# Scores of two batches by VectorE row sums instead of TensorE transposes and products

## The diff under test

For the third and fourth batch (`DOTS`) the context is no longer transposed, copied and multiplied on TensorE. A DMA puts W (256 numbers) onto all 128 partitions, and `dots` makes for each tile two row sums of products on VectorE, eight instructions for a batch, and then one that adds the bias. The spreading transposes stay. The copy of the second batch's transposed context goes from VectorE to ScalarE. The affine of the second tile goes from GpSimd to VectorE and those of the seventh and eighth from GpSimd to ScalarE; the weights' absolute sums, conversions and evacuations are shared out anew; and the orders of all five queues are new (those of VectorE and TensorE are shown up to the first products; the later orders, and those of GpSimd, ScalarE and the DMA queue, are left out).

```diff
-    AFFINE_ACT = [3, 5, 6, 7]
-    AFFINE_DVE = []
+    AFFINE_ACT = [3, 4, 5, 6, 7]
+    AFFINE_DVE = [1]
...
-    ABS_ACT = [[(0, 0, 3), (2, 6, 8), (3, 10, 11)], [(0, 0, 3), (2, 6, 9)], [(1, 1, 2), (2, 2, 3), (3, 3, 4)]]
-    ABS_DVE = [[(1, 3, 5), (1, 5, 6), (2, 8, 9), (3, 9, 10)], [(1, 3, 6), (3, 9, 11)], [(0, 0, 1)]]
+    ABS_ACT = [[(0, 0, 3), (2, 8, 9), (3, 9, 10), (3, 10, 11)], [(0, 0, 3), (1, 3, 6), (3, 9, 11)], [(1, 1, 2), (2, 2, 3), (3, 3, 4)]]
+    ABS_DVE = [[(1, 3, 5), (1, 5, 6), (2, 6, 8)], [(2, 6, 9)], [(0, 0, 1)]]
...
-    CONV_DVE = [[0, 3], [0, 2, 4], []]
-    CONV_POOL = [[1, 2, 4, 5], [1, 3, 5], [0, 1, 2, 3]]
-    OUT_DVE = [[3], [4]]
-    OUT_ACT = [[0, 1, 2, 4, 5], [0, 1, 2, 3, 5]]
+    CONV_DVE = [[0, 5], [1, 2, 3], []]
+    CONV_POOL = [[1, 2, 3, 4], [0, 4, 5], [0, 1, 2, 3]]
+    DOTS = [2, 3]
+    OUT_DVE = [[0], [2, 3]]
+    OUT_ACT = [[1, 2, 3, 4, 5], [0, 1, 4, 5]]
...
+        s_dot = sb("s_dot", [P, T, 2])
...
+        w_wide = hqT[:, HT - 1, 0:4, :].rearrange("p k c -> p (k c)").bitcast(F32)
...
-                    pool.wait_ge(ct_ps, B)
+                    pool.wait_ge(scores_sb, B)
...
         @block.scalar
...
+            act.dma_start(w_wide[:, :], W.broadcast_to([P, 2 * DC])).then_inc(wide_in, 16)
...
+            def dots(n):
+                dve.wait_ge(wide_in, 16)
+                dve.wait_ge(ctx_ld[n], 16)
+                dve.wait_ge(spread_sb, 1)
+                if n >= OUTS:
+                    dve.wait_ge(scores_ps, n - OUTS + 1)
+                spare = out_ring[:, n % OUTS, :].bitcast(F16).rearrange("p (t u d) -> p t u d", t=TB, u=2)
+                for k in range(TB):
+                    for u in range(2):
+                        v.scalar_tensor_tensor(out=spare[:, k, u, :], in0=ctx_sb[:, n, k, :], scalar=0.5,
+                                               in1=w_wide[:, u * DC:(u + 1) * DC], op0=ALU.mult, op1=ALU.mult,
+                                               accum_out=s_dot[:, n * TB + k, u:u + 1]).then_inc(dotted, 1)
+                dve.wait_ge(dotted, 2 * TB * (DOTS.index(n) + 1))
+                v.tensor_scalar(s_half[:, n * TB:(n + 1) * TB, :], s_dot[:, n * TB:(n + 1) * TB, :], b_quarter[:, 0:1], 1.0,
+                                ALU.add, ALU.mult).then_inc(scores_sb, 1)
...
+            def affine_x(i):
+                dve.wait_ge(slopes, SGROUP[i] + 1)
+                dve.wait_ge(icepts, UNIT[i] + 1)
+                v.tensor_scalar(c_all[:, i, 0:D], c_all[:, i, 0:D], slope[:, i:i + 1], icept[:, i:i + 1], ALU.mult,
+                                ALU.add).then_inc(affine_dve, 1)
...
         @block.vector
...
             ctx_out(0)
             spread_out()
-            half_scores(0)
             stats_x(0)
             gate_factors()
+            half_scores(0)
             sum_w(0, 0)
             sum_w(0, 1)
+            intercept(0)
             sum_w(0, 2)
-            intercept(0)
-            sum_w(0, 3)
             make_x(0)
+            stats_x(1)
+            max_x(0)
             scale_w(0)
+            conv_w(0, 0)
             weight_factor(0)
-            conv_w(0, 0)
-            stats_x(1)
-            ctx_out(1)
-            max_x(0)
+            conv_w(0, 5)
+            intercept(1)
+            affine_x(1)
+            make_x(1)
+            half_scores(1)
+            max_x(1)
             sum_w(1, 0)
-            conv_w(0, 3)
-            half_scores(1)
-            intercept(1)
-            sum_w(1, 1)
+            evac_w(0, 0)
             stats_x(2)
-            evac_w(0, 3)
-            make_x(1)
+            dots(2)
             scale_w(1)
+            sum_w(2, 0)
+            conv_w(1, 1)
+            conv_w(1, 2)
+            conv_w(1, 3)
+            evac_w(1, 2)
             intercept(2)
-            max_x(1)
-            conv_w(1, 0)
-            conv_w(1, 2)
-            conv_w(1, 4)
+            evac_w(1, 3)
+            stats_x(3)
+            stats_x(4)
+            dots(3)
+            make_x(2)
             weight_factor(1)
-            sum_w(2, 0)
-            stats_x(3)
-            scale_w(2)
-            stats_x(4)
-            half_scores(2)
-            evac_w(1, 4)
-            make_x(2)
             max_x(2)
             hidden(0)
+            intercept(3)
+            scale_w(2)
             stats_x(5)
+            hidden(1)
...
             def spread_scores(n):
...
+                if n in DOTS:
+                    pe.wait_ge(sj_sb, n)
...
         @block.tensor
...
             turn_ctx(1)
+            scores(1, "sums", 1)
             turn_w(0, 0)
             turn_w(0, 1)
-            scores(1, "sums", 1)
+            turn_x(0, "scores", 2)
+            spread_scores(1)
             turn_w(0, 2)
+            sum_w(1, "x", 1)
             turn_w(0, 3)
-            spread_scores(1)
-            turn_x(0, "scores", 2)
             turn_w(0, 4)
             turn_w(0, 5)
-            turn_ctx(2)
-            sum_w(1, "x", 1)
-            gate_product(0)
-            turn_x(1, "sums", 2)
             turn_w(1, 0)
             turn_w(1, 1)
             turn_w(1, 2)
-            sum_w(2, "x", 2)
             turn_w(1, 3)
-            scores(2, "sums", 3)
+            gate_product(0)
             turn_w(1, 4)
             turn_w(1, 5)
             spread_scores(2)
+            turn_x(1, "sums", 2)
             up_product(0)
-            turn_ctx(3)
             gate_product(1)
+            spread_scores(3)
+            sum_w(2, "x", 2)
             up_product(1)
-            scores(3, "scores", 3)
             gate_product(2)
-            spread_scores(3)
             up_product(2)
```

More of the change, by code:

```diff
@@ L193, in flamingo_gated_ffn @@
         row_in = sem("row_in")
+        wide_in = sem("wide_in")
+        dotted = sem("dotted")
         ctx_ld = [sem(f"ctx_ld{i}") for i in range(B)]
@@ L340, in _ @@
             turn_x(2)
+            turn_x(3)
             turn_w3(0)
-            turn_x(3)
+            turn_x(4)
             turn_w3(1)
-            turn_x(4)
+            turn_x(5)
+            turn_h(0)
             turn_w3(2)
-            turn_x(5)
+            turn_x(6)
             turn_w3(3)
-            turn_h(0)
+            turn_x(7)
             turn_h(1)
-            turn_x(6)
-            turn_x(7)
             turn_h(2)
             turn_h(3)
-            store(0)
             turn_x(8)
             turn_h(4)
+            store(0)
             turn_x(9)
             turn_h(5)
+            store(1)
             turn_x(10)
-            store(1)
+            store(2)
             turn_h(6)
-            store(2)
+            turn_h(7)
+            store(3)
             turn_x(11)
-            store(3)
             store(4)
+            turn_h(8)
+            store(5)
+            turn_h(9)
             turn_x(12)
-            turn_h(7)
-            store(5)
-            turn_h(8)
+            store(6)
+            turn_h(10)
             turn_x(13)
             turn_x(14)
-            turn_h(9)
-            store(6)
-            turn_h(10)
             store(7)
             turn_x(15)
+            turn_h(11)
             store(8)
-            turn_h(11)
             turn_h(12)
+            turn_h(13)
             store(9)
-            turn_h(13)
             store(10)
@@ L528, in _ @@
             affine_x(0)
+            slopes_x(1)
             conv_w(0, 1)
             conv_w(0, 2)
-            slopes_x(1)
+            quant_x(0)
             step_x(0)
-            quant_x(0)
+            quant_x(1)
+            conv_w(0, 3)
             conv_w(0, 4)
-            conv_w(0, 5)
-            affine_x(1)
+            conv_w(1, 0)
             slopes_x(2)
-            mean_x(0)
-            conv_w(1, 1)
-            quant_x(1)
-            dequant_up(0)
-            affine_x(2)
@@ L543, in _ @@
[L543 to L546, removed]
+            step_x(1)
+            dequant_gate(0)
+            conv_w(1, 4)
+            conv_w(1, 5)
+            affine_x(2)
+            affine_x(3)
+            dequant_up(0)
+            slopes_x(3)
+            quant_x(2)
+            hidden_floors()
+            dequant_x(1)
+            quant_x(3)
             conv_w(2, 0)
-            hidden_floors()
-            step_x(1)
             conv_w(2, 1)
-            quant_x(2)
@@ L552, in _ @@
-            slopes_x(3)
-            dequant_x(1)
             step_x(2)
-            quant_x(3)
             dequant_x(2)
             conv_w(2, 2)
-            affine_x(6)
+            mean_x(0)
             quant_x(4)
             quant_x(5)
+            step_x(3)
+            dequant_x(3)
             conv_w(2, 3)
-            step_x(3)
-            affine_x(7)
             quant_h(0)
-            dequant_x(3)
+            quant_x(6)
+            step_x(4)
+            quant_x(7)
+            dequant_x(4)
@@ L566, in _ @@
+            quant_h(1)
+            dequant_h(0)
             slopes_x(4)
-            quant_h(1)
-            quant_x(6)
             mean_x(1)
-            quant_x(7)
-            dequant_h(0)
```

(241 more changed lines are left out.)

## The program it belongs to

```python
def xattn(x, adj, W, b):              # x: ctx (4, 512, 128); adj: layernorm of x (4, 512, 512)
    si = einsum('bnd,d->bn', x, W[0, :128])
    sj = einsum('bnd,d->bn', x, W[0, 128:])
    return 0.6 * sigmoid(si[:, :, None] + sj[:, None, :] + b[0]) + 0.4 * adj

def bitlinear(x, w):                  # rmsnorm, then int8-like rows and ternary weights
    xn = rmsnorm(x)
    xq = clip(round(xn * s), -128, 127) / s        # s = 127 / max |xn| of the row
    wq = clip(round(w / m), -1, 1) * m             # m = mean |w| of the whole matrix
    return xq @ wq.T

x = x + tanh(g_xattn) * xattn(ctx, layernorm(x), W, b)
h = layernorm(x)
h = silu(bitlinear(h, w1)) * bitlinear(h, w2)      # w1, w2: (1408, 512)
out = x + tanh(g_ffn) * bitlinear(h, w3)           # w3: (512, 1408)
```

## Where the time went without the edit

| | |
|---|---|
| median of 2 runs | 158.83 us (158.63 to 159.03) |
| the profiled execution | 159.01 us, its span 157.2 us |
| TensorE matmul busy | 138.6 us (88% of the span) |
| VectorE busy | 116.7 us (74%) |
| ScalarE busy | 109.2 us (69%) |
| GpSimd busy | 100.1 us (64%) |
| chain that ended last | PE 76%, POOL 10%, DMA 7%, issue 2% |
| granted TensorE clock, mean | 0.985 |

### One profiled run, no edit

The page is one execution under the profiler, slowest core; times in us unless marked ns, Lnnn a source line. Parts: engine busy times, 40 slices in busy tenths (PEclk is TensorE's granted clock), DMA queues, the critical chain, the costliest instruction groups (busy, mean ns, idle before and its releaser), DMA issues.

```text
span 157.2 us, 2423 instructions
## 1 busy us (share of the span) xinstructions
PE 138.6 (88%) x743; PEld 76.1 (48%) x743; DVE 116.7 (74%) x177; ACT 109.2 (69%) x176; POOL 100.1 (64%) x156
## 2 busy tenths in 40 slices
PE   0941898559999999999999999999999999999991
PEld 0821686149546455444444444444444444444540
DVE  0248888698888779999998669398993698439531
ACT  3067997996985979978889744736887873551350
POOL 3031889968784893473997599627995597891020
PEclk9999999996999999999999999999999999999998
DMA  5999999998019369146185622711840079949513
GB/s 142 305 390 395 408 402 413 387 375 310 19 38 169 80 130 179 27 98 93 36 192 117 133 73 53 210 62 33 190 94 6 17 176 207 223 117 182 170 70 130
DMA packets 45237, 26.94 MB, mean 171 GB/s; under 512 B 35751, under 2 KB 37800, under 8 KB 45224
## 3 DMA queue, kind: packets, MB, share of 16 engines
q1 hardware_dynamic: 45216, 26.78, 62.0%
q10 hardware_dynamic: 8, 0.00, 0.0%
HBM read 13.89 MB, written 4.19 MB: 115 GB/s over the span
## 4 chain that ended last, share of the span: by engine, by line
PE 76%; POOL 10%; DMA 7%; issue 2%; SPq 1%; DVE 1%; ACT 0%; POOLq 0%; ACTq 0%; DVEq 0%
PE ps L1234 47%; PE ps L1268 24%; DMA raw_room<-in_L_ffn_w_dram 7%; POOL raw_room L495 4%; POOL raw L495 2%; PE ps L1176 1%; PE ps L1221 1%; POOL xq L480 1%; POOL c_all L441 1%; SPq L283 1%; POOL ln_r L426 1%; PE ps L1183 1%; POOL ln_ve L425 1%; POOL rnorm L450 1%; DVE out_ring L1031 0%
## 5 line engine op out<-in xcount | busy, mean ns | idle before, releaser
L1234 PE MATMUL ps<-w2T,xqT 128*128 128x512 f16 (+1 forms) x192 | 40.9, 363 | 0.0
L1234 PE MATMUL ps<-w1T,xqT 128*128 128x512 f16 (+1 forms) x192 | 40.6, 361 | 0.0
L1268 PE MATMUL ps<-w3T,hqT 128*128 128x512 f16 x176 | 40.1, 379 | 0.0
L994 DVE SCALAR_TENSOR_TENSOR raw<-ps,deq,raw_room 128x1408 f32<-128x1408 f32 x16 | 26.9, 1684 | 12.6 <-PE ps L1234 9.2
L697 ACT ACTIVATE raw_room<-ps,deq 128x1408 f32<-128x1408 f32 x16 | 22.9, 1433 | 15.1 <-PE ps L1234 13.6
L1234 PEld LDWEIGHTS ps<-w2T,xqT 128*128 128x128 f16 x192 | 18.7, 98 | 20.2 <-issue 0.4
L1234 PEld LDWEIGHTS ps<-w1T,xqT 128*128 128x128 f16 x192 | 18.8, 99 | 19.4 <-issue 0.2
L1268 PEld LDWEIGHTS ps<-w3T,hqT 128*128 128x128 f16 x176 | 17.2, 98 | 19.3
L1001 DVE TENSOR_REDUCE h_top<-raw 128x1 f32<-128x1409 f32 x16 | 25.7, 1608 | 0.1
L507 POOL TENSOR_SCALAR hq<-raw,h_scale 128x1408 f16<-128x1408 f32 x15 | 21.7, 1449 | 1.3 <-DMA hqT<-hq 0.8
L708 ACT ACTIVATE junk<-raw 128x1410 f16<-128x1410 f32 x16 | 21.9, 1370 | 0.1
(11 more groups left out here) (97 smaller groups left out, 176.5 us busy)
## 6 DMA issues: line engine op xcount, KB each, us to landing
c_all<-in_x_dram SPq DMA_DIRECT2D x16, 256.0 KB, 9.6
out_dram<-out_ring SPq DMA_DIRECT2D x16, 256.0 KB, 2.3
raw<-in_L_ffn_w_dram SPq DMA_DIRECT2D x4, 704.0 KB, 11.2
raw_room<-in_L_ffn_w_dram SPq DMA_DIRECT2D x3, 768.0 KB, 8.8
raw<-in_L_ffn_w_dram SPq DMA_DIRECT2D x3, 768.0 KB, 11.4
hq<-in_ctx_dram SPq DMA_DIRECT2D x4, 256.0 KB, 9.9
raw_room<-in_L_ffn_w_dram SPq DMA_DIRECT2D x1, 512.0 KB, 11.0
raw<-in_L_ffn_w_dram SPq DMA_DIRECT2D x1, 512.0 KB, 10.6
```

The costliest lines, as they stand in the source:

```text
L994: v.scalar_tensor_tensor(out=hid[:, t % HS, 0:H], in0=ps_up[:, 0:H], scalar=deq[:, 1, t:t + 1], in1=gate[:, t % GATES, :], op0=ALU.mult, o ...
L1234: last = m.matmul(bank[:, lo:hi], xqT[:, i % XT, k, :], wT[w][:, k, lo:hi], start=(k == 0), stop=(k == KD - 1))
L1268: last = m.matmul(ps_y[t % 2], hqT[:, t % HT, k, :], w3T[:, :, k, :], start=(k == 0), stop=(k == KH - 1))
```

## Expected

The end was taken to be set by TensorE's unbroken stretch from 39.60 us: its start, its work and its staying unbroken. 158.8 - 0.8 (work in it) - 1.6 (idle time before it) = 156.4 us, range 153.6 to 159.4.

## Timing with the edit

Slower: a run takes 0.66% more time than it did.

| | before | after |
|---|---|---|
| median | 158.96 us (42 runs) | 159.48 us (43 runs) |
| profiled execution | 159.01 us, span 157.2 us | 159.17 us, span 157.3 us |
| TensorE matmul busy | 138.6 us | 136.5 us |
| VectorE busy | 116.7 us | 123.8 us |
| ScalarE busy | 109.2 us | 109.5 us |

The ratio after to before is 1.0066, 95% interval 1.0046 to 1.0085: slower by a little, about 1.0 us, where 1.5% faster was forecast. TensorE lost 2.1 us of busy time and the time did not fall.

What follows compares the result with a forecast made beforehand.

Steps and rivals of the forecast that it cites:

- the unbroken TensorE stretch: TensorE from 39.60 to 154.00 us, practically without idle time; its beginning, work and staying unbroken were said to set the end.
- takes 1.23 us out of it: In the unbroken stretch: fourth batch's transposes (0.44 us) and score products (0.79 us) go; 0.8 us net of work that may enter.
- a VectorE product of 128 elements: On VectorE: about 0.25 to 0.35 us each, 16 together 4 to 5.6 us, half ahead of the second weight's scale.
- TensorE's 6.39 us of idle time before the stretch: Window from 14.30 to 39.60 us: of this idle time some 1.6 us was expected to go.
- 1.18 us as score products: Before the unbroken stretch: the third batch's score products leave the last piece of the chain, 1.18 us.
- 0.4 us by the orders: Before the unbroken stretch: the new orders were to remove 0.4 us of TensorE's idle time.
- what VectorE gives up: On VectorE: two weight sums and one context copy, about 2.5 us by estimate, set against the 16 new products.
- TensorE's second sum ahead of waits for conversions: Before the unbroken stretch: the new order puts the second weight's sum on TensorE ahead of waits for conversions.
- The way to the other side that was named: Products delay second scale and first hidden tile by 5.6 us; stretch begins late with holes: 162.0 us; over 2% slower 0.11.

## Review

### Why the prediction was wrong

The main cause: in the new orders, moving the scores to VectorE costs 2.6 us more than it gives, and the new orders and shares, which by themselves gain 2.1 us, hide most of it. With the scores of the two batches back on TensorE and everything else of the change kept, the kernel took 156.77 us; the changed kernel took 159.38 us and the kernel before 158.90 us on the same chip. The cost of the swap depends on the orders: with the swap alone, in the old orders, the kernel took 166.33 us against 157.67 us, as TensorE waited 4.24 and 1.84 us for VectorE's products and ran at half its clock from the first of these waits to about 46 us.

Point by point:

- Forecast: the unbroken TensorE stretch (39.60 to 154.00 us) sets the end, and the change takes 1.23 us out of it. The work went as said. But the stretch did not stay unbroken: it got 0.98 us of holes between 39.60 and 51.06 us, waiting for the first up product's weight, the first hidden tile and the third tile's x.
- Forecast: a VectorE product of 128 elements is about 0.25 to 0.35 us, 16 of them 4 to 5.6 us. Right: eight take 1.94 us and the instruction behind them 0.23 us, 4.3 us for both batches.
- Forecast: of TensorE's 6.39 us of idle time before the stretch some 1.6 us go, 1.18 us as score products and 0.4 us by the orders. This is the step that failed. The idle time rose to 7.67 us and the first up product started 0.51 us later. The forecast took the products to run beside the weights' conversions, paid for by what VectorE gives up. In the trace they stand in the way of the conversions: TensorE's sum for the second weight was through at 26.74 us, 0.4 us earlier than before, but VectorE made the scale only at 30.19 us (27.60 us before), as it had the statistics of two tiles and eight products to do first. That is 2.6 us later, and the score products taken off TensorE were worth 1.18 us. Besides, the 1.18 us are busy time and not idle time, and they were read where TensorE ran mostly at half its clock; eight like them took 0.79 us at full clock.
- Not in the sum at all: the DMA that puts W on every partition. It reads the same kilobyte 128 times at the head of the load. With it the loads ran at 262 GB/s from 6 to 8 us (356 before) and ScalarE's first sum began at 10.30 us instead of 9.20. Given 128 different kilobytes to fetch (rows of x in W's place), the kernel took 158.19 us instead of 159.38. So about 1.2 us of the 2.6 us is this DMA. With the DMA of W behind the loads of the second weight the time was 1.0023 of the kernel before instead of 1.0066, and the second scale came 1.9 us earlier. The Trainium skill, "DMA: Bandwidth & Descriptors", section "Issuing engines are not separate DMA queues", says that DMAs issued from SyncE and ScalarE run on the same DMA engines. The trace is in line with it, since a DMA issued by ScalarE slowed SyncE's loads.
- The rest of the 2.6 us, about 1.4 us, is put down to VectorE's time ahead of the scale and the hidden tile that TensorE wants. The traces show that time (2.2 us ahead of the scale, as much again ahead of the hidden tile); no run took it away by itself. With W's DMA behind the loads and the first eight products behind the second scale the kernel took 157.64 us, 0.9 us above the kernel with the scores on TensorE, at four runs each and with spreads that overlap (156.68 to 158.36 and 156.43 to 157.00 us). How much of the 1.4 us is the products' place and how much their sum stays open.
- Forecast: the new orders bring TensorE's second sum ahead of waits for conversions. The side was right, and the size was under-rated: 0.4 us of the forecast was given to the orders, and they gain 2.1 us (the third up product starts at 48.95 us instead of 50.90).
- The way to the other side that was named: it ends at 162.0 us if the products delay the second weight's scale and the first hidden tile. They did, but the time is not 162.0 us: the orders paid for most of it. The measured 159.48 us lies 0.1 us above the range.

Last, the clock, of which the prediction said nothing. In the kernel before, TensorE was busy 3.0 us of the 7 us from 29 to 36 us, and then the granted clock fell to 0.50 (1.2 GHz) from about 36.6 to 40 us:

```profile
36.00:38.00 2.00, 2.00 (x20) 2.00 (x18) 1.75 (x7) 1.60 (x2) 2.00 (x4) 0.65 1.05 383
38.00:40.00 2.00, 2.00 (x13) 1.48 (x12) 1.64 (x2) 1.22 (x4) 0.82 (x3) 0.50 0.33 121
```

All that TensorE did there is on the chain that ended last, without a hole (start, length, what; the last line is four transposes like those of the second, at full clock):

```profile
37.45 1.30 PE ps L1221 x12
38.75 0.85 PE ps L1183 x4
39.60 2.65 PE ps L1234 x12
...
50.63 0.44 PE ps L1183 x4
```

The eight score products took 1.18 us here and 0.79 us at full clock, the twelve transposes of the weight 1.30 us (0.67 us in the kernel after), the four spreading transposes 0.85 (0.44) and the first up product 2.65 (2.38): 1.7 us in all. In the changed kernel and in the one with its scores back on TensorE the clock in these windows is 1.00. So up to 1.7 us of the 2.1 us that the new orders gain is, by this estimate, a clock that no longer falls; up to, because at full clock the first up product might have waited for its weight instead. How much less stays open: the kernel before with W's DMA added took 159.33 us in the one execution that kept a mean clock of 1.00 and 159.59 us in one at 0.986, which would put it nearer to 0.3 us, but these are two executions. The fall goes with the old orders: in every execution of the kernel before beside the experiments the mean granted clock was 0.967 to 0.989, and in none of the changed kernel was it under 0.994.

### What to carry to other kernels

Work that is moved from the engine that is full to one that is "only" 74% busy must be priced in the stretch where it lands: here VectorE was 87% busy there and had the scale that everybody waited for behind it. A small constant load that fetches one place for every partition belongs behind the large loads, not ahead of them. Before a row is used as the price of work to be taken out, look at the granted clock beside it. When a change mixes a swap with new orders, run each half alone before keeping both: here the new orders, which the forecast gave 0.4 us, gained 2.1 us, and the swap that gave the change its name cost more than that.

### What the runs showed of the hardware

- 128 reads of the same kilobyte of HBM at the head of a load cost 1.2 us more than 128 reads of different ones (159.38 and 158.19 us), and slowed the loads beside them: 262 GB/s from 6 to 8 us with the one, 314 with the others.
- VectorE slowed down beside GpSimd. These are the affine that moved to VectorE and the instruction behind it, in the kernel after, while GpSimd converted two groups (3.30 us from 19.41 us on):

```profile
20.14 1.27 DVE L938 TENSOR_SCALAR c_all<-c_all,slope,icept 128x512 f32<-128x512 f32 x1
21.45 1.73 DVE L949 SCALAR_TENSOR_TENSOR c_all<-th_ring,t,c_all 128x512 f32<-128x512 f32 x1
```

  An instruction like the second, on as many elements, took 0.74 us at 15.51 us in the same kernel. No run has the affine on VectorE alone, but a VectorE `tensor_scalar` on twice the elements took 0.82 us at 18.61 us, ahead of GpSimd's conversions. The Trainium skill, "SBUF — State Buffer", section "Who interferes with whom", says that a VectorE instruction with two SBUF inputs contends with a GpSimd instruction that reads SBUF, and so does a `tensor_scalar` in a two-port mode. The trace agrees for the first (1.73 us against 0.74); for the affine it shows the longer time (1.27 us), but not the mode.
- A VectorE product with a row sum is two instructions, 0.28 us and 0.08 us, that overlap: eight pairs of 128 elements take 1.94 us, 0.21 us a pair after the first.
